# Five of ten tables picked whole in step 0, in turn with split ones, with eight staging places and layer 1's weights loaded in one go

### Which function is being tuned?

```
e = jnp.stack([tbl_f[ids[:, f]] for f in range(27)], axis=1)      # 2048 x 27 x 128, fp32
x = einsum('bfd,bgd->bfg', e, e).reshape(2048, 27 * 27)[:, TRIL]  # 351 pairs below the diagonal
h = concatenate([bottom, x, bottom], axis=1)                      # 2048 x 607
h = maximum(h @ W_top1 + b_top1, 0)                               # 607 x 512
h = maximum(h @ W_top2 + b_top2, 0)                               # 512 x 256
y = h @ W_top3                                                    # 256 x 1
```

### What was edited?

Picks 0, 1, 3, 5 and 7 are whole in step 0, the others split. Two more staging places lie in hid1 and w2_sb, so that eight tables are loaded without a wait, and the loads of layer 1's first weights and of layer 2's wait for the tables there to be split. ScalarE now makes the high halves only behind the copies of picks, in an order of its own, and also the row numbers (row_id), ahead of its first loads of ids. The three pair chunks of layer 1's weights are all loaded behind tile 0's scratch reads (the third was behind tile 1's); layer 2's are loaded behind pick 1 of step 1. In the last tile one scratch read moves from SyncE's queue to ScalarE's.

```diff
-STAGES = 6
-STAGE = [3, 4, 5, 0, 1, 2, 0, 1, 2, 0]
-
-WHOLE = range(0, 3)
-SPLIT_ORDER = [*range(len(WHOLE), NP), *WHOLE]
+STAGES = 8
+STAGE = [3, 4, 0, 5, 1, 6, 2, 7, 0, 1]
+
+WHOLE = [0, 1, 3, 5, 7]
+SPLIT_ORDER = [n for n in range(NP) if n not in WHOLE] + WHOLE
 SPLITS = {n: place + 1 for place, n in enumerate(SPLIT_ORDER)}
+
+HIGHS_BEHIND = [[2], [0], [4], [1], [6], [3], [8], [9], [5], [7]]
+HIGHS = {n: place + 1 for place, n in enumerate(n for highs in HIGHS_BEHIND for n in highs)}
...
+                        hid1[:, :, :].rearrange("p a b -> p (a b)"), w2_sb[:, :, :].rearrange("p a b -> p (a b)")]
...
+        in_products, in_features, in_hid1, in_w2 = range(3), range(3, 6), range(6, 7), range(7, 8)
...
+        def wait_splits(queue, stages):
+
+            queue.wait_ge(low_ready, max(SPLITS[n] for n in range(NP) if STAGE[n] in stages))
...
+            wait_splits(sp, in_hid1)
             sp.dma_start(w1_staged[0], w_bottom[0, :, :]).then_inc(w1_loaded[0], 16)
...
-                        if unit == 0:
-                            for c in (0, 1) if t == 0 else (2,):
+                        if tile == 0:
+                            for c in range(CHUNKS):
                                 load_w1_pairs(c)
                     else:
                         for c in range(CHUNKS):
-                            if c != 1 or tile < ALL_TILES - 1:
+                            if c == 0 or tile < ALL_TILES - 1:
                                 read_scratch(sp, tile, c, last_pairs_loaded[t][c])
...
             def load_weights():
+                wait_splits(act, in_w2)
...
-                        act.wait_ge(low_ready, NP)
+                        wait_splits(act, in_features)
...
-                    act.wait_ge(low_ready, max(SPLITS[n] for n in range(NP) if STAGE[n] < per_place))
+                    wait_splits(act, in_products)
...
+            act.wait_ge(iota_ready, 1)
+            nc.scalar.copy(row_id[:, :], row_id_i[:, :]).then_inc(consts_ready, 1)
             for g in range(PIDS_RING):
                 load_pids(g)
-            high_half(SPLIT_ORDER[0])
-            for g in FIRST_PIDS[:3]:
-                load_pids(g)
...
-                        if item[:2] == ("pick", 0) and item[2] + 1 < NP:
-                            high_half(SPLIT_ORDER[item[2] + 1])
-                        if item == ("pick", 0, 0):
-                            for g in FIRST_PIDS[3:]:
+                        if item == ("h2", LAST_UNIT - 1, 0):
+
+                            wait_written(act, ALL_TILES - 1)
+                            read_scratch(act, ALL_TILES - 1, 2, last_pairs_loaded[UNIT_TILES - 1][2])
+                        if item[:2] == ("pick", 0):
+
+                            for g in [FIRST_PIDS[:3], FIRST_PIDS[3:]][item[2]] if item[2] < 2 else []:
                                 load_pids(g)
-                        if item == ("pick", 0, NP - 1):
+                            for n in HIGHS_BEHIND[item[2]]:
+                                high_half(n)
+                        if item == ("pick", 1, 1):
                             load_weights()
...
-            dve.wait_ge(iota_ready, 1)
-            nc.vector.tensor_copy(row_id[:, :], row_id_i[:, :]).then_inc(consts_ready, 1)
             dve.wait_ge(consts_ready, 1)
 
             def low_half(n):
-                dve.wait_ge(high_ready, SPLITS[n])
+                dve.wait_ge(high_ready, HIGHS[n])
```

More of the change, by code:

```diff
@@ L221, in build @@
         table_size = PICK_CHUNKS * DIM
-        per_place = STAGES // 2
         stage_places = [products[:, :, :, :].rearrange("p g j m -> p (g j m)"),
-                        features[:, TILES, :, :, :].rearrange("p m f g -> p (m f g)")]
-        staged = [stage_places[n // per_place][:, n % per_place * table_size:(n % per_place + 1) * table_size]
-                  .rearrange("p (c d) -> p c d", d=DIM) for n in range(STAGES)]
+                        features[:, TILES, :, :, :].rearrange("p m f g -> p (m f g)"),
+                        hid1[:, :, :].rearrange("p a b -> p (a b)"), w2_sb[:, :, :].rearrange("p a b -> p (a b)")]
+        staged = [stage_places[place][:, n * table_size:(n + 1) * table_size].rearrange("p (c d) -> p c d", d=DIM)
+                  for place, n in [(0, 0), (0, 1), (0, 2), (1, 0), (1, 1), (1, 2), (2, 0), (3, 0)]]
+        in_products, in_features, in_hid1, in_w2 = range(3), range(3, 6), range(6, 7), range(7, 8)
         w1_staged = [hid1[:, n * HIDDEN1 // UNIT:(n + 1) * HIDDEN1 // UNIT, :].rearrange("p a b -> p (a b)")
```

### What does the profiler show before the change?

How to read it: one execution, slowest core, us unless ns; L and a number is a source line. 1 busy time by engine, 2 the same in 40 slices (tenths; PEclk the granted TensorE clock), 3 DMA queues, 4 the chain that set the end, 5 groups by cost and what they waited for, 6 DMA issues and landing times.

```text
span 397.7 us, 8182 instructions
## 1 busy us (share of the span) xinstructions
PE 377.6 (95%) x3116; PEld 367.1 (92%) x3116; DVE 237.0 (60%) x737; ACT 160.3 (40%) x290; POOL 266.0 (67%) x285
## 2 busy tenths in 40 slices
PE   8798898499999999999999999999999999999987
PEld 7588897499999999999999999999999999999876
DVE  5599983497627765486627574676438754670110
ACT  1228443124354344434354444434353344435422
POOL 4777777777777777777777777777777776730020
PEclk9898999869999999999999999999999999999999
DMA  7996555533634434353634444352625344420220
GB/s 199 268 260 181 134 139 157 138 74 86 151 78 129 113 101 116 84 143 78 153 78 132 98 124 100 109 126 68 162 68 140 97 122 98 107 66 9 61 59 0
DMA packets 50396, 45.81 MB, mean 115 GB/s; under 512 B 30604, under 2 KB 42401, under 8 KB 50357
## 3 DMA queue, kind: packets, MB, share of 16 engines
q0 software_dynamic: 8896, 18.22, 18.9%
q1 hardware_dynamic: 29124, 16.18, 15.2%
q10 hardware_dynamic: 12336, 10.89, 11.0%
HBM read 39.27 MB, written 5.98 MB: 114 GB/s over the span
## 4 chain that ended last, share of the span: by engine, by line
PE 83%; DMA 6%; DVE 5%; SPq 2%; ACT 1%; issue 1%; ACTq 0%; POOL 0%; DVEq 0%
PE shared L661 34%; PE prods L749 24%; PE shared L673 10%; PE turned L733 7%; PE shared L695 6%; DVE onehot L601 3%; DMA products<-in_tbl 3%; DVE halves L528 2%; DMA scratch<-products 2%; PE shared L657 1%; DMA hid<-in_w_pairs 1%; PE prods L673 1%; SPq L357 1%; DMA x<-scratch 1%; SPq L296 1%
## 5 line engine op out<-in xcount | busy, mean ns | idle before, releaser
L339 POOL DMA_INDIRECT rows<-in_tbl,gids x274 | 262.6, 958 | 88.8 <-issue 81.7
L601 DVE TENSOR_SCALAR onehot<-pids,row_id 125x256 fp32r<-125x256 int32 x584 | 179.9, 379 | 92.7 <-PE shared L661 88.3
L661 PE MATMUL shared<-onehot,halves 125*128 125x256 f32 x1216 | 167.9, 293 | 8.7 <-DVE onehot L601 8.7
L661 PEld LDWEIGHTS shared<-onehot,halves 125*128 125x128 f32 x1216 | 154.9, 196 | 10.0 <-issue 8.1
L749 PEld LDWEIGHTS prods<-features 128*108 128x108 f32 x1024 | 100.2, 175 | 2.6 <-issue 1.0
L749 PE MATMUL prods<-features 128*108 128x108 f32 x1024 | 101.3, 258 | 1.1 <-issue 0.5
L484 ACT COPY products<-prods 108x864 f32<-108x864 f32 x64 | 56.2, 879 | 49.7 <-PE prods L749 49.7
L450 ACT COPY features<-shared 128x256 f32<-128x256 f32 x79 | 29.4, 373 | 105.3 <-PE shared L661 100.7
L673 PE MATMUL shared<-x_half,w_half 128*128 128x256 f32 (+1 forms) x336 | 45.4, 285 | 0.0
L733 PE MATMUL turned<-ident,rows 128*128 128x128 f32 x274 | 41.7, 279 | 2.4 <-ACT features L472 2.4
L472 ACT COPY features<-turned 128x512 f32<-128x512 f32 (+2 forms) x80 | 40.3, 525 | 5.0 <-issue 2.1
(11 more groups left out here) (34 smaller groups left out, 93.3 us busy)
## 6 DMA issues: line engine op xcount, KB each, us to landing
pids<-in_pick_ids ACTq DMA_DIRECT2D x73, 128.0 KB, 3.4
scratch<-products SPq DMA_DIRECT2D x62, 91.1 KB
rows<-in_tbl,gids POOLq DMA_INDIRECT x274
products<-in_tbl SPq DMA_DIRECT2D x7, 448.0 KB
x<-scratch SPq DMA_DIRECT2D x47, 52.0 KB
features<-in_tbl SPq DMA_DIRECT2D x3, 448.0 KB
x<-in_bottom_t SPq DMA_DIRECT2D x8, 128.0 KB
x<-scratch SPq DMA_DIRECT2D x47, 6.5 KB
```

The source lines that it names most:

```text
L339: pool.indirect_dma_start(rows[:, q % ROW_SLOTS, j * DIM:(j + 1) * DIM], None, tables[f][:, :], bass.IndirectOffsetOnAxis(ap=gids[:, s, t ...
L601: nc.vector.tensor_scalar(onehot[0:PICK_PART, w % ONEHOT_RING, :], ids[0:PICK_PART, :], row_id[0:PICK_PART, c:c + 1], None, ALU.is_equal). ...
L661: last = nc.tensor.matmul(dst, halves[0:PICK_PART, n, c, half, :], onehot[0:PICK_PART, (g * PICK_CHUNKS + c) % ONEHOT_RING, :], start=(hal ...
```

### How long did it take before?

| | before |
|---|---|
| profiled execution, its time | 399.56 us |
| its span | 397.7 us |
| mean granted TensorE clock | 0.979 of full speed |
| PE busy | 377.6 us (95%) |
| DVE busy | 237.0 us (60%) |
| ACT busy | 160.3 us (40%) |
| POOL busy | 266.0 us (67%) |
| PE busy from 20 to 30, 70 to 80, 100 to 350 us | 9.40, 4.21, 250.00 us |
| DVE busy in the same stretches | 9.96, 4.21, 151.70 us |

### What was expected?

VectorE was taken to bound the kernel in step 0 and the first half of step 1, later TensorE. The sum was 401.2 - 7.4 (earlier pick) - 1 (clock) = 392.8 us, predicted as 393 us, range 389 to 398.

### Faster or slower?

Change in run time: -2.6%.

The changed kernel takes 390.21 us (median of 4, 390.08 to 390.87); the kernel before took 400.98 us beside it (median of 4, 400.04 to 401.86). The ratio is 0.9735, 95% interval 0.971 to 0.976. The profiled execution took 390.87 us, its span is 389.0 us, and the clock granted to TensorE is 1.0 throughout (0.979 before).

What follows compares the result with a forecast made beforehand.

Steps and rivals of the forecast that it cites:

- the moved load: Step 1: third pair chunk issued at about 65 us instead of 74.67, TensorE's pick starts at about 73 us, 7.4 us earlier.
- TensorE's clock: Step 1, pick behind the chunk wait: took 3.75 us against 2.27; less idle time ahead adds about 1 us of gain.
- the forecast's sum: Step 1, start of the late pick: 68.7 + 2.5 (one-hots) + 1.3 (split) gives about 73 us.
- The earlier start of tile 0: Into step 1: tile 0's products about 2 us earlier, cutting VectorE's 7.52 us wait for the first pair chunk.
- VectorE's wait ahead of its first low half: Step 0: 3.83 us of idle time, shortened by a split table one load earlier, with one batch of one-hots fewer ahead.
- The way to a slower kernel: Whole picks at lower clock, TensorE bounds step 0, later loads hold VectorE, earlier chunk buys nothing: 403 us; slower 0.07.

### Why was the prediction right?

The forecast was 393 us (389 to 398), faster; measured were 390.21 us. The direction and the mechanism were right: most of the gain comes from the moved load, most of the rest from an earlier start of step 1. The forecast gain was 8.4 us (7.4 for the moved load, 1 for TensorE's clock); measured were 10.8 us by the medians taken side by side and 8.7 us between the two profiled executions.

**The main cause: the third chunk of layer 1's weights is loaded behind tile 0's scratch reads instead of tile 1's.** Moved alone, in the kernel before, this load took the time from 399.75 to 393.72 us, 6.0 us less. Beside the same executions of the kernel before, the changed kernel with only its last scratch read put back into SyncE's queue took 391.33 us, 8.4 us less: the load is 6.0 of these 8.4 us. With everything changed except the load the kernel took 399.09 us, against 399.75: nothing measurable. Before, SyncE issued the chunk at 74.67 us, VectorE split it at 78.62, and its next one-hots, and with them TensorE's pick 6 of step 1, stood behind that, with TensorE idle for 6.04 us. After, the split is at 71.85 us and the pick at 73.39 instead of 80.25 us. Forecast were a start at about 73 us and a gain of 7.4 us; measured were 6.86 us in the two traces, of which 4.58 us are there with the load alone (a start at 75.67 us). The path was the forecast one: once the chunk is there in time, VectorE's order sets the start, and the one-hots ahead of the split began at 69.40 us, where the forecast's sum has 68.7.

**The earlier start of tile 0 counts only behind the moved load.** Two whole picks more push two low halves of VectorE behind pick 9. With three whole picks instead of five, and the high halves in the order that this asks for, VectorE takes 28.55 us instead of 26.06 from its first low half to the three low halves of the features, tile 0's products start at 45.06 us instead of 43.42, the first pair chunks are issued at 62.56 instead of 59.75 us, and tile 2's products come 2.29 us later; the kernel took 393.23 us. This is the second part of the gain. The prediction had this part, as a start about 2 us earlier that shortens the wait for the first chunk, but put it within the 7.4 us of the third. With the load left late it vanishes: TensorE reaches the third chunk sooner and waits 7.08 instead of 6.04 us.

**The clock was sized too low.** The prediction added 1 us for a clock that would not fall behind the wait. From pick 6 to tile 2's products it is 11.95 us before and 10.39 after: 1.56 us. Before, the granted clock is 0.50 from 80 to 84 us, the 1.2 GHz level, behind the 6.04 us of idle time; in the changed kernel it is 1.00 there. With 54 transposes filling the wait in the kernel before, 1.04 us of idle time were left and the clock stayed at 1.00, with 24 of them 4.46 us were left and it fell to 0.50. The Trainium skill (TensorE: Matmul & The Clock Gate, "What's actually happening") says that the throttled state is the default and that activity releases it; these traces agree, 0.50 behind 4.46 us of idle time, 1.00 behind 1.04 us. A shorter wait went either way: behind 1.71 us of idle time ahead of pick 4 the clock of the kernel before is 0.71 from 70 to 74 us, and behind 1.72 us in the run with 24 transposes it is 1.00 there. Filling the wait alone gave no time that can be measured, 398.85 against 399.0 us: in its trace the 1.35 us that the clock gives back (10.60 instead of 11.95 us) are partly lost again, since pick 6 itself starts 0.64 us later.

**What the sum did not have.** It ends with the products of tile 2: from there, it says, TensorE has the same work. In the two traces the parts are 6.86 us (pick 6, forecast 7.4), 1.56 us (clock, forecast 1) and 0.28 us (the tail: one of the last scratch reads now issued by ScalarE, which the prediction did not weigh): 8.7 us of span against the forecast 8.4. That the sum came so close is luck in part: the first term was half a microsecond too large and the second half a microsecond too small. The other 2.1 us lie between the profiled executions and the medians: the profiled execution of before took 399.56 us against a median of 400.98, that of after 390.87 against 390.21. They need no further cause in the change. The kernel before varies: 19 later executions of it on one chip took 398.42 to 402.06 us, median 399.75, at mean clocks of 0.974 to 0.991, with 400.82, 400.93 and 402.06 us at 0.974; the changed kernel had 1.0 in all four. Beside these 19, the changed kernel with only its last read put back gained 8.4 us, and the traces put that read at about 0.3 us: 8.7 us again. So most of the 2.6 us between the forecast sum of 392.8 and 390.21 is likely to lie in which executions were compared. The prediction feared a lower clock for the whole picks; with five of them it is 1.00 from 10 to 20 and from 30 to 40 us, where the kernel before has 0.89 and 0.83. It is 1.00 there with three whole picks too, so their number is not what keeps it up. What does, and what it is worth by itself, was not tried.

**The earlier start shows only over several executions.** The prediction had VectorE's wait ahead of its first low half get shorter, because the table of the first split pick is the third load and not the fourth, the products of tile 0 start about 2 us earlier, and those of tile 1 stay within half a microsecond. The two traces by themselves seem to deny it: VectorE's wait grew from 3.83 to 4.31 us, the products of tile 0 came 0.55 us earlier and those of tile 1 1.17 us later. But up to there the kernel before with the load alone moved, and with 24 and 54 transposes added, runs the same instructions as the kernel before, and the changed kernel with the load put back, and with the tail's read put back, the same as the changed kernel. The first low halves of these three and then of these two (it starts at 16.62 us in the trace of before, at 16.17 in that of after):

```profile
16.89 1.23 DVE L528 TENSOR_TENSOR halves<-products,halves 125x1024 fp32r<-125x1024 f32 x1 [1.98 <-ACT halves L434]
17.10 1.23 DVE L528 TENSOR_TENSOR halves<-products,halves 125x1024 fp32r<-125x1024 f32 x1 [4.17 <-ACT halves L434]
16.77 1.23 DVE L528 TENSOR_TENSOR halves<-products,halves 125x1024 fp32r<-125x1024 f32 x1 [3.68 <-ACT halves L434]
15.35 1.23 DVE L539 TENSOR_TENSOR halves<-products,halves 125x1024 fp32r<-125x1024 f32 x1 [3.54 <-ACT halves L445]
15.26 1.23 DVE L535 TENSOR_TENSOR halves<-products,halves 125x1024 fp32r<-125x1024 f32 x1 [3.36 <-ACT halves L445]
```

Each of the three new starts is earlier than each of the four old ones, by 1.25 us on average: ScalarE's first high half, which waits for the table, starts at 14.18 to 15.10 us instead of 15.54 to 16.02. VectorE's idle time ahead of it is not clearly shorter, since fewer one-hots lie ahead. From the first low half to those of the features VectorE then takes 26.1 us in six of the seven (26.77 in the other): the two low halves that are spared pay for the batch of one-hots that now comes behind the first low half. On average over the four and the three traces, tile 0's products start at 42.86 instead of 44.48 us, the first pair chunk is split at 64.58 instead of 66.44, and tile 1's products start at 60.23 instead of 60.11: 1.6 and 1.9 us earlier and 0.1 us later, about as forecast. Pick 4 of step 1, behind tile 1's products, no longer waits for the first chunk (1.71 us in the trace of before) and starts at 66.72 instead of 67.49 us.

**The way to a slower kernel** was, in the prediction, whole picks at a lower clock, later first identifiers and a later load of layer 1's first weights. The whole picks took 3.6 to 3.7 us each throughout, at a clock of 1.00. The first pick started at 7.98 instead of 7.33 us. The later load of layer 1's first weights (46.94 instead of 29.88 us) held up VectorE little: their addition starts at 50.57 us, as the one-hots ahead of it end.

### What carries over to other kernels?

When an in-order engine feeds the one that sets the time, look for a small load that it waits for and ask what stands ahead of that load in its queue: here a weight chunk stood behind the scratch traffic of a tile that had nothing to do with it, and moving its issue was worth 6.0 of the 8.4 us measured beside it. Two waits in a row hide one another: the second gain (five whole picks) measured as zero until the later wait was gone, so a part that shows nothing alone should be tried again with the other in place. And read a step of a microsecond from several executions that share it: here one pair of traces showed 0.55 us of a start that came 1.6 us earlier on average.

### What was not expected of the hardware?

- The landing of a table moves by about a microsecond between executions of the same instructions: ScalarE's first high half, which waits for it, starts at 15.10, 14.27 and 14.18 us in the three profiles that begin as the changed kernel does, with the DMA engines full from 10 to 20 us in each (a share of 1.04 or 1.05).
- The same 24 transposes of the identity took 4.15 to 5.38 us at the kernel's start, over all profiles, and 2.78 us in the middle, at a clock recorded as 1.00 in both places, which made the first filling too short.
- The time that SyncE takes to issue the six scratch reads of tile 1 varies: 2.65 and 2.66 us in the kernels before and after, 3.76 and 3.81 us in the two with added transposes, and 4.56 us in the changed kernel with its tail put back, which has no added transposes. The cause is open.
